# Selective scan: three of sixteen products with C made by GpSimd instead of VectorE

### What does this kernel compute?

```
u = silu(causal_conv(x @ W_in)[first 256 columns])
delta = softplus(u @ W_x[:, :64] @ W_dt + b_dt)
B, C = u @ W_x[:, 64:80], u @ W_x[:, 80:96]          # 16 states
h[t, n] = exp(delta[t] * A[n]) * h[t-1, n] + delta[t] * B[t, n] * u[t]
y[t] = sum over n of h[t, n] * C[t, n] + u[t] * D
```

### Which lines change?

A new tile `c_row` in SBUF holds the C row of one state. For states 5, 9 and 12 ScalarE copies the C row from PSUM into it (`c_out`, after its second decay of the next state and before its copy of the B row three states on), GpSimd multiplies the states by it (a new `times_c`, behind its `times_b` three states on), and VectorE leaves these products out. Two semaphores, `hc_pool` and `c_sb`, are new; the helpers `on_pool` and `on_dve` count the products of either engine. TensorE's order of work is unchanged, only its waits differ, and VectorE waits for GpSimd's product before it writes the slot of `hst` again.

```diff
+        c_row = sb("c_row", [P, T])
...
+        ON_POOL = (5, 9, 12)
+
+        def on_pool(m, n):
+
+            return len(ON_POOL) * m + sum(k <= n for k in ON_POOL)
+
+        def on_dve(m, n):
+
+            return 17 * m + n + 1 - on_pool(m, min(n, NST - 1))
...
+            def times_c(m, n):
+                at(pool, "h_sb", 2 * (NST * m + n) + 2)
+                at(pool, "c_sb", on_pool(m, n))
+                at(pool, "y_sum", 17 * m + n - 2)
+                g_.tensor_tensor(hc[:, n % 3], hst[:, n % 3], c_row[:, :].unsqueeze(1).broadcast_to((P, 2, T)), ALU.mult).then_inc(s["hc_pool"], 1)
...
                 for n in range(NST):
                     if n + 3 < NST:
                         times_b(m, n + 3)
+                    if n in ON_POOL:
+                        times_c(m, n)
...
+            def c_out(m, n):
+                at(act, "c_ps", NST * m + n + 1)
+                at(act, "hc_pool", on_pool(m, n) - 1)
+                A(c_row[:, :], bank[2], ACT.Copy).then_inc(s["c_sb"], 1)
...
+                    if n in ON_POOL:
+                        c_out(m, n)
                     if n + 3 < NST:
                         b_out(m, n + 3)
...
+                if n - 3 in ON_POOL:
+                    at(dve, "hc_pool", on_pool(m, n - 3))
                 v_.tensor_tensor_scan(hst[:, n % 3, h, :], bank[(6 if n else 4) + h], bu[:, n % 3, h, :], 0.0, ALU.mult, ALU.add).then_inc(s["h_sb"], 1)
...
-                    times_c(m, n - 1)
+                    if n - 1 not in ON_POOL:
+                        times_c(m, n - 1)
...
             def row_c(m, n):
-                if n:
-                    at(pe, "hc_sb", 17 * m + n)
+                if n - 1 in ON_POOL:
+                    at(pe, "c_sb", on_pool(m, n - 1))
+                elif n:
+                    at(pe, "hc_sb", on_dve(m, n - 1))
...
             def y_add(m, n):
-                at(pe, "hc_sb", 17 * m + n + 1)
+                if n in ON_POOL:
+                    at(pe, "hc_pool", on_pool(m, n))
+                else:
+                    at(pe, "hc_sb", on_dve(m, n))
```

More of the change, by code:

```diff
@@ L210, in build @@
         bc_ps dtl_ps bc_hi bc_res1 bc_mid_s bc3_mid bc3_low dtl_sb z_ps z_sb zexp_sb softp delta_sb du_sb delta_set
-        b_ps b_sb bu_sb a_ps h_sb c_ps hc_sb y_sum yg_sb o_ps
+        b_ps b_sb bu_sb a_ps h_sb c_ps hc_sb hc_pool c_sb y_sum yg_sb o_ps
         ln1_stat ln1_var ln1_log ln1_rstd x1_sb x1b_sb x1T_ps x1T_sb cT_ps cT_sb k_ps rotk_sb k_sb k_heads_sb v_ps v_sb q_ps rotq_sb q_sb
@@ L1294, in y_last @@
             def y_last(m, h):
-                at(pe, "hc_sb", 17 * m + 15 + h + 1)
+                at(pe, "hc_sb", on_dve(m, NST - 1 + h))
                 MM(y_ps[:, h], ident[:, :], hc[:, (NST - 1) % 3, h, :], start=False, stop=True, skip_group_check=True).then_inc(s["y_sum"], 1)
```

### Where does the old version spend its time?

How to read it: one execution, slowest core, us unless ns; L and a number is a source line. 1 busy time by engine, 2 the same in 40 slices (tenths; PEclk the granted TensorE clock), 3 DMA queues, 4 the chain that set the end, 5 groups by cost and what they waited for, 6 DMA issues and landing times. The chain is left out here.

```text
span 1269.8 us, 18803 instructions
## 1 busy us (share of the span) xinstructions
PE 1024.8 (81%) x5079; PEld 554.4 (44%) x5080; DVE 878.0 (69%) x1689; ACT 724.7 (57%) x2021; POOL 542.5 (43%) x372
## 2 busy tenths in 40 slices
PE   6797888879797988888797977787782999999930
PEld 2334434444344345334443442343342666666620
DVE  1687798579668957985796689669864444444467
ACT  3667757665685667576656855474481444444420
POOL 2564356246614652563367246525702233233323
PEclk9899999789888979997899889799996999999975
DMA  4000000000100010000000000000123111111133
GB/s 103 9 1 26 1 1 22 20 1 1 34 9 1 1 42 1 1 16 27 2 1 25 10 1 1 25 1 1 40 111 107 36 42 42 42 43 42 44 102 117
DMA packets 39398, 36.52 MB, mean 29 GB/s; under 512 B 6560, under 2 KB 35360, under 8 KB 38944
## 3 DMA queue, kind: packets, MB, share of 16 engines
q1 hardware_dynamic: 33792, 25.99, 7.1%
q0 software_dynamic: 4352, 8.99, 2.0%
q10 hardware_dynamic: 1184, 0.70, 0.3%
HBM read 23.99 MB, written 11.67 MB: 28 GB/s over the span
## 5 line engine op out<-in xcount | busy, mean ns | idle before, releaser
L409 POOL TENSOR_TENSOR scan<-du,w 128x1024 f32<-128x1024 f32 x128 | 300.4, 2353 | 317.2 <-ACT w L554 219.7
L810 DVE TENSOR_TENSOR_SCAN scan<-bank,scan 128x512 f32<-128x512 f32 x240 | 285.0, 1208 | 16.1 <-ACT bank L566 15.9
L1291 PE MATMUL y_ps<-w,ident 128*128 128x512 f32 x480 | 232.4, 607 | 0.0
L566 ACT ACTIVATE bank<-delta,a_neg 128x512 f32<-128x512 f32 x240 | 166.5, 694 | 114.4 <-DVE scan L810 113.6
L816 DVE TENSOR_TENSOR w<-scan,bank 128x1024 f32<-128x1024 f32 x120 | 143.1, 1192 | 1.1 <-PE bank L1281 0.8
L472 POOL DMA_INDIRECT y<-aoT,dest x72 | 69.0, 959 | 173.4 <-DVE aoT L1134 169.1
L1291 PEld LDWEIGHTS y_ps<-w,ident 128*128 128x128 f32 x480 | 93.4, 195 | 73.1 <-issue 60.5
L1093 DVE TENSOR_TENSOR zpos<-zabs,bank 128x512 f32<-128x512 f32 x74 | 50.8, 686 | 80.7 <-PE bank L1557 79.6
L1281 PE MATMUL bank<-bc,sel 96*128 96x512 bf16 x128 | 50.0, 391 | 66.6 <-DVE w L816 63.3
L554 ACT ACTIVATE w<-bank 128x512 f32<-128x512 f32 x121 | 71.0, 587 | 42.6 <-PE bank L1272 42.4
L1380 PE MATMUL bank<-ident,prob 128*128 128x128 f32 x512 | 73.1, 284 | 26.5 <-ACT pT L609 15.9
(11 more groups left out here) (244 smaller groups left out, 1948.2 us busy)
## 6 DMA issues: line engine op xcount, KB each, us to landing
qk<-xg SPq DMA_DIRECT2D x79, 65.0 KB, 1.9
cn<-in_ctx SPq DMA_DIRECT2D x8, 256.0 KB, 2.6
mask_b<-in_mask SPq DMA_DIRECT2D x8, 256.0 KB, 3.3
w<-in_w1T SPq DMA_DIRECT2D x1, 2048.0 KB, 8.2
w<-in_w3T SPq DMA_DIRECT2D x1, 2048.0 KB, 7.7
prob<-in_w2T SPq DMA_DIRECT2D x1, 2048.0 KB, 7.7
u<-y SPq DMA_DIRECT2D x4, 512.0 KB, 4.7
w<-in_x SPq DMA_DIRECT2D x6, 256.0 KB, 2.8
```

Source lines behind the costliest of these rows:

```text
L409: g_.tensor_tensor(bu[:, n % 3], du[:, :, :], b_row[:, n % 3, :].unsqueeze(1).broadcast_to((P, 2, T)), ALU.mult).then_inc(s["bu_sb"], 1)
L566: A(bank[(6 if n else 4) + h], delta[:, h, :], ACT.Exp, scale=a_neg[:, h, n:n + 1]).then_inc(s["a_ps"], 1)
L810: v_.tensor_tensor_scan(hst[:, n % 3, h, :], bank[(6 if n else 4) + h], bu[:, n % 3, h, :], 0.0, ALU.mult, ALU.add).then_inc(s["h_sb"], 1)
L1291: last = MM(y_ps[:, h], ident[:, :], hc[:, n % 3, h, :], start=False, stop=False, skip_group_check=True)
```

### How long did it take before?

| | |
|---|---|
| time, median of 3 runs | 1270.99 us (1269.62 to 1275.39) |
| the profiled execution | 1271.61 us, span 1269.8 us |
| TensorE busy | 1024.8 us (81%) |
| VectorE busy | 878.0 us (69%) |
| ScalarE busy | 724.7 us (57%) |
| GpSimd busy | 542.5 us (43%) |
| the expert stage and the end | from about 1010 us on |

### What was predicted before the run?

VectorE was taken to set the scan stage's pace, tied by the other engines' order; 24 products at about 1.35 us net loss each add 32 us, 1271 + 32 = 1303 us, range 1266 to 1322.

### Faster or slower?

Run time went up by 7.4%.

| | before | after |
|---|---|---|
| time, median | 1270.93 us (10 runs) | 1365.92 us (9 runs) |
| ratio | | 1.074, 95% interval 1.0717 to 1.0763 |
| profiled execution, span | 1269.8 us | 1359.1 us |
| a scan stage, from the first recurrence to the first use of y, mean of 8 | 66.9 us | 79.0 us |
| from there to the next scan stage, mean of 7 | 48.6 us | 46.9 us |

The kernel became 95 us slower. Between the two profiled executions the spans differ by 89.3 us, and more than all of that lies in the scan stages: 8 x 12.1 = 97 us. (The two rows on stages are worked out from the start times of VectorE's recurrences and of its first read of y in the timelines.)

The account below looks back on a forecast made before the run.

Parts of the forecast that it names:

- the wait at its centre: Scan stage: TensorE stands in its order at the addition of GpSimd's product k, with the C row of state k+2 behind it.
- The saving of 24 x 1.19 = 28.6 us on VectorE: Scan stage: three products of 1.19 us leave VectorE, said to set the pace, in each of 8 batches, 28.6 us.
- The C row two states behind a product of GpSimd, 1.7 us late: After a GpSimd state k, the C row of k+2 is there at about 9.6 us; VectorE wants it at 7.9.
- The price, 2.9 us from the start of the addition to the end of the C row: TensorE, addition of product k to end of next C row: about 2.9 us with one convolution tap between, 3.8 with two.
- The C row as all that VectorE awaits from TensorE: Behind TensorE's held addition, only the late C row of state k+2 was counted as delaying VectorE, at its product k+2.
- A small wait for the slot of the states: VectorE's recurrence of state k+3 wants the slot at about 6.4 us; GpSimd's C product ends at 6.7, a small wait.
- The sum per product, 1.35 us: Each moved product loses its saved 1.19 us and 0.9 to 1.9 us beside it; net about 1.35, times 24.
- The forecast's 32 us: Total added time: 24 x about 1.35 = 32 us more, all of it before the attention stage.

### Why was the prediction wrong?

It forecast 1303 us in a range up to 1322, and 1366 us were measured. The direction was right, and so was the wait at its centre, but the loss was three times as large: a saving of 28.6 us that the forecast took as given did not come, and the load on GpSimd had no price in it.

**The main cause of the 95 us.** TensorE adds GpSimd's product in program order and stands idle until it is there (89.2 us in all); C rows, convolution and step sizes, which need nothing of GpSimd, come late behind it, and VectorE with them. With TensorE adding a ready tile in place of GpSimd's product, and all other work kept, the kernel took 1310.0 us and not 1366; with this wait alone put onto a kernel that had GpSimd's load already, it went from 1295.1 to 1349.7 us. Either way the wait is worth 54 to 55 us.

**The saving of 24 x 1.19 = 28.6 us on VectorE.** This step failed altogether. VectorE was read as the engine that sets the pace, since it was busy for 58.51 of the 62 us of a scan stage and hardly waited. With GpSimd's load kept, no wait of TensorE and no copy of the C row, the kernel without VectorE's 24 products took 1301.8 us, with them 1295.1 us. The profile before had a sign of it: ScalarE's decays waited 113.6 us for VectorE's recurrences, and GpSimd's B products 219.7 us for ScalarE, whose B copies stand between these decays. So the others follow close behind VectorE, and a VectorE that drops an operation soon waits for them: without the 24 products its waits for decays grew from 15.5 to 26.2 us and those for GpSimd's products from 5.2 to 9.0. A third wait, in the attention stage, grew from 23.4 to 32.9 us, and why is open. In the changed kernel VectorE's busy time did not even fall (878.0 and 879.4 us): its products took 27.7 us less and two small operations of the routing, blocked by GpSimd, 21.5 more.

**The C row two states behind a product of GpSimd, 1.7 us late.** The forecast had TensorE held at the addition, and this row late behind it. Right as a mechanism, and mis-sized. VectorE's products waited 54.6 us for it, 2.3 us for each of the 24, and up to 4.7 us at state 12. The price, 2.9 us from the start of the addition to the end of the C row, was taken at the full clock. At state 12, after 4.9 us idle, TensorE's granted clock was 0.51, about 1.2 GHz, and this stretch took 5.86 us, where the same work took 3.54 us in the kernel before. In all, the additions were busy for 260.1 us and not 232.4.

**The C row as all that VectorE awaits from TensorE.** ScalarE's step sizes of the next batch wait for TensorE too, and the decays stand behind them in ScalarE's order: the recurrences' waits for decays grew from 15.9 to 38.8 us. When the addition was moved one step back, behind the C and B rows, VectorE's waits for C rows at the products between the steps fell to 3.7 us, but those for decays grew to 48.5 us, those for the routing's ranks from 9.9 to 28.5 and those for the last state's C row to 18.8, and the kernel still took 1353.5 us.

**A small wait for the slot of the states.** Right: 7.1 us in all.

**The sum per product, 1.35 us.** The forecast sets times of the changed kernel that hold about 0.4 us of gaps (6.4 us for four recurrences and a product, whose durations make 6.0) against 9.6 us of the kernel before that hold none. Like with like the term is about 0.9 us, and the sum 22 us and not 32.

**What the forecast left out.** GpSimd's load had no price of its own in it. The three extra operations a batch alone, on the kernel before and read by nobody, brought it to 1295.1 us (+2.0%). A copy of 128x4 elements on VectorE took 16.5 us instead of 1.3 in 8 batches, and in seven of them it ended with GpSimd's operation; if all of this counts, it is more than half of the 26 us. The trace before already had such a case: a cast of 128x8 elements took 1.46 us and ended with GpSimd's operation. The Trainium skill, page "SBUF — State Buffer", section "SBUF: two separate sides", says that GpSimd and VectorE share a pair of ports as an exclusive lock, held for a whole instruction, and that VectorE needs it when both inputs are in SBUF or in a two-port mode. The trace agrees: in the changed kernel `oh_all` (two inputs in SBUF) went from 0.45 to 1.51 us, whereas the recurrences and products, with one input in PSUM, stayed at 1.21 and 1.20 us beside the same GpSimd operations. The copy, with one input in SBUF, went from 0.16 to 1.78 us; which mode it ran in the trace does not show. The Trainium skill, page "Perfetto Trace Analysis", section "Optimizing Scalar/DVE Operations", warns that moving work between these two engines might not help; here the load alone cost 26 us.

**The sum as the runs show it.** Load alone +26 us; VectorE's 24 products dropped +7 (no gain, within the intervals); ScalarE's copies and the real C rows +8 (within the intervals); TensorE's wait +54: together 95 us. This goes step by step from kernel to kernel, so each price holds with the steps before it. The forecast's 32 us were 28.6 saved and so 61 lost to lateness. That is near the 54 measured for the wait, and partly by luck, since the C row came later than it had been put and the decays were not in it. The 63 us that it fell short are the saving that did not come (28.6 + 7), the load (26) and the copies (8), less the 7 by which the lateness was put too high. The blocking of the small operations is not needed for a loss: with state 12 alone on GpSimd, where no such operation lies, the kernel took 1301.2 us, 30 us more for 8 products. How much of the 54 us is the lower clock and how much the idle time was not separated.

### What carries over to other kernels?

Before work is moved to a slower engine, follow its result to the engine that reads it, and see what stands behind that read in the reader's order: here a product of 2.35 us, which on GpSimd stands behind another of the same length, held TensorE's other work, and the change cost about 4 us for each product of 1.19 us taken off VectorE. That an engine is busy for 94% of a stretch does not yet make it worth relieving: here the other engines start on its semaphores, and the time taken off it came back as waits. A late read may go where the reader has slack, but count first what else the reader feeds: moving it one step back gave only 0.9% here.

### What did the runs show of the hardware that was not expected?

- A VectorE copy of 128x4 elements between SBUF tiles took 2.32 us while GpSimd ran a multiplication of 2.34 us with both inputs in SBUF, and 0.16 us on average before. A multiplication with one input in PSUM, 1.20 us, was not lengthened.
- TensorE's granted clock was 0.51 over the 5.8 us after a stretch of 5 us with 0.15 us of work, and four passes of an addition took 3.78 us in place of 1.88. A wait of 3.4 us at state 5 was followed by an addition of 2.61 us, and the granted clock of the 5.3 us from that addition's start was 0.68.
